# Head norm on the centred numerators, scaled on VectorE from PSUM, and masked keys loaded by DMA

## Chip, core and metric

One core of a Trainium2 chip runs the kernel. The metric is the device time of one execution in microseconds (us). Engines: TensorE (PE), VectorE (DVE), ScalarE (ACT), GpSimd (POOL) and SyncE (SP), whose queue issues the loads and stores. PEld is PE's weight load.

## What is computed

Eight batches of 256 tokens of width 128 pass one attention layer of the mLSTM kind, whose keys and values are both the context, and then a mixture-of-experts feed-forward.

```python
log_f_cum = jnp.cumsum(jax.nn.log_sigmoid(fg), axis=-1)
log_D = jnp.where(ltr, log_fg_mat + ig[:, :, None, :], -jnp.inf)
D = jnp.exp(log_D - max_log_D)
C = (qh @ kh.T) / sqrt(dh) * D                    # 8 heads of 16
normalizer = jnp.maximum(jnp.abs(jnp.sum(C, -1)), jnp.exp(-max_log_D))
h = C / (normalizer + 1e-6) @ vh
h_norm = (h - h.mean(-1)) / jnp.sqrt(h.var(-1) + 1e-5) * norm_w
x = x + h_norm
x = x + ffn(_layernorm(x))                        # 2 shared, 16 routed experts, top 4
```

With numerator n (C times v) and denominator d, h is n / d. So h_norm is (n - mean n) / sqrt(var n + 1e-5 d squared), and d needn't be divided by. The changed kernel uses this.

## The kernel before

The work of a batch is split into two units of four heads, 16 units u in all. The loop over slots v = 0 to 15 handles unit v on DVE, unit v + 1 on PE ahead of it. A pair of batches has four slots, i = v // 4 and r = v % 4. Each engine has its own program, written out in slot order; engines meet by semaphores alone, and an engine that waits holds up everything behind in its program.

In a slot PE does exponents(v + 1), in even slots make_state, in odd slots from 3 turn_heads(v - 3) and turn_heads(v - 2), then in r = 1 gates, then heads(v - 1) and products(v + 1), then turn_queries (r = 0) or turn_rows (r = 3), and the router's products. ACT takes the exponents through Exp into D (decay), POOL cuts D's upper triangle (causal), and DVE multiplies it with the products in PSUM into C (weigh, L1124). pQK, pE and pT are single: products(v + 1) waits until C of unit v is made.

The head norm of batch b runs so. heads (L838 to L843) leaves numerators and the row sums, which come from a column of ones in vx, transposed in pH; take_heads (ACT, L567) copies them into hT; turn_heads (PE, L854) transposes them back into pT, four transposes per batch. In slot 2b + 3 DVE makes the denominator (normalizers, L1143 to L1151) and then h, its sum and the centred hc (centre_heads, L1157 to L1164); ACT squares hc (L571). In slot 2b + 4 DVE sums the squares (head_variance, L1172), ACT makes hrstd by Ln and Exp (head_rstd, L577 and L580) as one of the last things of its slot, behind first_norm and take_queries (r = 0) or high_rows and row_factors (r = 2), and in slot 10 also take_x2. In slot 2b + 5 POOL multiplies hc by hrstd and by norm_w and adds x (finish, L402 to L412). The next batch's turn_heads may write pT when h is out of it (N_SCALED).

gate_rows (DVE, L1072 to L1095) makes once per pair the log-gate rows Gst and Mst, which exponents waits for, and FM and negc for ACT's row factors.

Keys are needed with the other head of each pair of heads zeroed, since a block of 32 partitions holds two heads. split_keys (POOL, L385) multiplies ctxT by a parity column, two operations of 128x512 per pair.

From slot 16 on the experts run: up, spread_gate (L903), ACT's gelu, weigh_experts on DVE, down. Slot 16 is the join: last heads and turns, logits(1), turn_gate(0).

## Time and profile before

| | |
|---|---|
| median of 3 runs | 177.68 us (177.46 to 179.74) |
| the profiled execution | 180.08 us |
| its span in the profile | 178.3 us |
| mean granted PE clock | 0.971 |

The span is what the profile's times count, from the first to the last instruction; the execution is 1.8 us longer. The profiled execution lies 2.4 us above the median. Slots 0 to 15 fill the span to about 101 us, the experts the rest. Two lines of the page, each digit a fortieth of the span, tenths of busy time:

```profile
PE   6589689989798897987997996999998899999992
DVE  1626753599679995899879997871427844534421
```

### The profile page before, as it was taken

Reading aid. Unit: us, or ns where it says so; the run is one execution under the profiler, and the core shown is the slowest. Engines: PE = TensorE matmul, PEld = TensorE weight load, DVE = VectorE, ACT = ScalarE, POOL = GpSimd, SP = SyncE. Lnnn points to the kernel's source line nnn. Section 1 sums busy time; section 2 is a strip of 40 time slices with the busy share of each in tenths; the row PEclk is TensorE's granted clock in tenths of the full one; section 3 lists DMA queues with packets and bytes.
Section 4 is the critical chain, followed back from the end, with each engine's and each line's share of the span. In section 5 each row is a group of like instructions: output and inputs, shape, how many; then the busy total and the mean of one; then the engine's idle time right before and its main releaser. Section 6 shows DMA issues by size and latency. Waiting matters only on the chain.

```text
span 178.3 us, 3405 instructions
## 1 busy us (share of the span) xinstructions
PE 157.7 (88%) x1127; PEld 113.6 (64%) x1127; DVE 116.1 (65%) x336; ACT 111.9 (63%) x236; POOL 110.0 (62%) x108
## 2 busy tenths in 40 slices
PE   6589689989798897987997996999998899999992
PEld 3134576767666766656775764768785778888850
DVE  1626753599679995899879997871427844534421
ACT  2325654855667648876764548577799877766711
POOL 5190396022279190894999827986976578776820
PEclk9969956999999999999999999999999999999999
DMA  4899000000000000000000000000000000220022
GB/s 164 244 351 325 12 0 4 2 0 4 2 0 4 0 4 0 0 0 6 2 4 0 0 2 0 6 0 0 0 4 0 0 0 0 61 63 0 0 59 59
DMA packets 7376, 6.14 MB, mean 34 GB/s; under 512 B 320, under 2 KB 6464, under 8 KB 7360
## 3 DMA queue, kind: packets, MB, share of 16 engines
q1 hardware_dynamic: 7216, 5.38, 10.0%
q10 hardware_dynamic: 144, 0.56, 0.8%
q8 instruction: 9, 0.15, 0.3%
q14 instruction: 7, 0.06, 0.1%
HBM read 4.88 MB, written 1.05 MB: 33 GB/s over the span
## 4 chain that ended last, share of the span: by engine, by line
PE 47%; POOL 16%; DVE 16%; issue 9%; ACT 8%; DMA 3%; DVEq 0%; ACTq 0%; POOLq 0%
POOL D L393 5%; PE pQK L903 4%; POOL keys L385 3%; PE pE L920 3%; DVE C L1124 3%; PE pE L922 3%; PE pE L921 3%; DMA x_sb<-x 3%; PE pQK L808 2%; PE pH L948 2%; PE pH L753 2%; PE pH L946 2%; POOL y L407 2%; PE pH L950 2%; PE pH L949 2%
## 5 line engine op out<-in xcount | busy, mean ns | idle before, releaser
L1256 DVE TENSOR_TENSOR spares<-pQK,spares 128x512 f32<-128x512 f32 x32 | 22.0, 689 | 25.8 <-PE pQK L903 14.4
L393 POOL TENSOR_SCALAR_AFFINE_SELECT D<-D 128x1024 f32<-128x1024 f32 x16 | 18.1, 1130 | 33.3 <-ACT D L560 33.3
L1124 DVE TENSOR_TENSOR C<-pQK,D 128x1024 f32<-128x1024 f32 x16 | 19.4, 1214 | 9.0 <-PE pQK L808 5.6
L645 ACT ACTIVATE sel<-spares 128x512 fp32r<-128x512 f32 x29 | 18.3, 630 | 6.1 <-DVE spares L1256 5.2
L808 PE MATMUL pQK<-qT,keys 32*128 32x128 f32 x256 | 19.5, 292 | 1.8 <-DVE C L1124 1.1
L808 PEld LDWEIGHTS pQK<-qT,keys 32*128 32x128 f32 x256 | 16.5, 194 | 6.0 <-issue 6.0
L560 ACT ACTIVATE D<-pE 128x1024 f32<-128x1024 f32 x16 | 16.2, 1013 | 3.4 <-PE pE L789 3.4
L385 POOL TENSOR_SCALAR keys<-ctxT,parity 128x512 f32<-128x512 f32 x8 | 14.2, 1779 | 5.2 <-DVE parity L1282 5.2
L448 POOL TENSOR_TENSOR Mst<-spares,sel 128x512 fp32r<-128x512 f32 x10 | 13.0, 1296 | 6.6 <-ACT sel L645 6.6
L785 PE MATMUL pE<-sel,Gst 128*128 128x256 f32 x64 | 12.2, 315 | 3.0 <-DVE Gst L1087 2.8
L635 ACT ACTIVATE spares<-pE 128x512 f32<-128x512 f32 x24 | 14.1, 589 | 0.0
L448 POOL TENSOR_TENSOR Gst<-spares,sel 128x512 fp32r<-128x512 f32 x10 | 12.9, 1295 | 1.2 <-ACT sel L645 1.2
L903 PE MATMUL pQK<-gateT,esel 128*128 128x512 f32 x32 | 12.7, 396 | 0.9 <-DVE gateT L1245 0.9
L448 POOL TENSOR_TENSOR sel<-spares,sel 128x512 fp32r<-128x512 f32 x9 | 11.7, 1297 | 1.8 <-ACT sel L645 1.8
L920 PE MATMUL pE<-x2hi,up_hi 128*128 128x512 f32 x24 | 11.2, 468 | 1.3 <-ACT spares L635 1.3
L785 PEld LDWEIGHTS pE<-sel,Gst 128*128 128x128 f32 x64 | 9.0, 197 | 5.2 <-DVE Gst L1087 4.3
L789 PE MATMUL pE<-Mst,sel 128*128 128x256 f32 x64 | 10.8, 292 | 0.4 <-DVE Mst L1091 0.4
L567 ACT ACTIVATE hT<-pH 128x256 f32<-128x256 f32 x16 | 6.1, 379 | 6.1 <-PE pH L843 6.0
L789 PEld LDWEIGHTS pE<-Mst,sel 128*128 128x128 f32 x64 | 9.1, 197 | 0.6 <-DVE Mst L1091 0.6
L922 PE MATMUL pE<-x2hi,up_lo 128*128 128x512 f32 x24 | 9.5, 395 | 0.0
L921 PE MATMUL pE<-x2lo,up_hi 128*128 128x512 f32 x24 | 9.5, 394 | 0.0
L437 POOL TENSOR_TENSOR x2lo<-x2T,x2hi 128x512 fp32r<-128x512 f32 x4 | 5.1, 1272 | 6.8 <-ACT x2hi L603 6.8
(177 smaller groups left out, 397.2 us busy)
## 6 DMA issues: line engine op xcount, KB each, us to landing
x_sb<-x SPq DMA_DIRECT2D x4, 256.0 KB, 7.5
ctxT<-ctx_cols SPq DMA_DIRECT2D x4, 256.0 KB, 7.8
ctx_sb<-ctx_rows SPq DMA_DIRECT2D x4, 256.0 KB, 7.1
out<-spares SPq DMA_DIRECT2D x3, 256.0 KB, 2.3
up_sb<-up_w SPq DMA_DIRECT2D x1, 576.0 KB, 6.9
down_sb<-down_w SPq DMA_DIRECT2D x1, 576.0 KB, 7.3
cst<-consts ACTq DMA_DIRECT2D x1, 544.5 KB, 4.3
out<-spares SPq DMA_DIRECT2D x2, 128.0 KB, 1.9
```

Of the source, the lines that this page charges most:

```text
L385: last = nc.gpsimd.tensor_scalar(keys[:, e, cols], ctxT[:, cols], parity[:, e:e + 1], None, ALU.mult)
L393: nc.gpsimd.affine_select(out=d, in_=d, pattern=[[0, UHEADS * TILES], [1, P]], compare_op=ALU.is_ge, fill=0.0, base=0, channel_multiplier= ...
L448: nc.gpsimd.tensor_tensor(gact_lo[n % 3], gact[n % 4], gact_hi[n % 3].bitcast(F32), ALU.subtract).then_inc(gact_lo_ready, 1)
L560: nc.scalar.activation(D[:, u % 2, :, :, :].rearrange("p h k s -> p (h k s)"), pE[:, :, :, :].rearrange("p h k s -> p (h k s)"), ACT.Exp). ...
L645: nc.scalar.activation(gact_hi[n % 3], gact[n % 4], ACT.Copy).then_inc(gact_hi_ready, 1)
L785: nc.tensor.matmul(pE[:, 2 * half:2 * half + 2, k, :], Gst[:, i % 2, k * P:(k + 1) * P], sel[:, r:r + 2, :], start=(k == 0), stop=False, s ...
L789: last = nc.tensor.matmul(pE[:, j, :, :], sel[:, bb * HEADS + q * UHEADS + j, :], Mst[:, i % 2, :], start=False, stop=True, skip_group_che ...
L808: last = nc.tensor.matmul(pQK[:, 2 * group + e, k, :], keys[rows, e, a + k * P:a + (k + 1) * P], qT[rows, i % 2, t:t + P], start=True, sto ...
L903: nc.tensor.matmul(spread_bank(n), esel[:, 2 * c:2 * c + 2, :].rearrange("p e n -> p (e n)"), gateT[:, g * PTOK:(g + 1) * PTOK], start=Tru ...
L920: nc.tensor.matmul(up_bank(n), up_hi[:, w], x2hi[:, t], start=True, stop=False)
L1124: nc.vector.tensor_tensor(C[:, u % 2, :, :, :].rearrange(flat), pQK[:, :, :, :].rearrange(flat), D[:, u % 2, :, :, :].rearrange(flat), ALU ...
L1256: nc.vector.tensor_tensor(gact[n % 4], spread_bank(n), act[n % 4], ALU.mult).then_inc(gact_ready, 1)
```

## The change

Four things are changed.

1. turn_heads no longer transposes: it multiplies hT by a matrix `centre` (identity less 1/16 over each head's 16 columns; the column of sums passes unchanged), so that pT holds centred numerators. `centre` is made once by two DVE operations.
2. normalizers ends at the maximum. square_heads squares the numerators straight from pT and puts eps times d squared into a 17th column of hsq, by a second ACT operation of 16 columns; head_variance sums 17 columns. centre_heads is gone.
3. scale_heads, new on DVE, multiplies pT by hrstd into y1. It stands at the end of even slots 4 to 14, in slot 16 and, for the last batch, in slot 18. turn_heads of the next batch waits for it (heads_scaled). POOL's finish drops its first operation and moves up from odd to even slots, since y1 is now double. In slot 16 logits(1) moves ahead of the turns on PE, and router_differences(1) ahead of the norm on DVE.
4. Keys: POOL zeroes `keys` by two memsets, and SP loads each head's 16 rows from HBM into its place, eight DMAs of 32 KB per pair. split_keys and the parity column are gone.

```diff
@@ -50,7 +51,7 @@
-N_NEG, N_MAX, N_EPS, N_INV, N_SCALED, N_SUM, N_CENTRED, N_VAR, NORM_STEPS = 1, 2, 3, 4, 5, 6, 7, 8, 8
+N_NEG, N_MAX, N_VAR, NORM_STEPS = 1, 2, 3, 3
 R_SUM, R_TOP, R_INV, R_CUT, R_REST, R_PROB, ROUTER_STEPS = 1, 2, 3, 4, 5, 6, 6
...
@@ -343,11 +340,23 @@
-            for i in range(3):
-                load_pair(i)
+            def load_keys(i):
+
+                sp.wait_ge(keys_zeroed, min(i, 1) + 1)
+                cols = slice(i * PTOK, (i + 1) * PTOK)
+                for head in range(HEADS):
+                    rows = slice(head * HD, (head + 1) * HD)
+                    sp.dma_start(keys[rows, head % 2, cols], ctx_cols[rows, cols]).then_inc(keys_loaded[i], 16)
+
+            load_pair(0)
+            load_keys(0)
+            load_pair(1)
+            load_keys(1)
             sp.dma_start(up_sb[:, :], up_w).then_inc(weights_loaded, 16)
             sp.dma_start(down_sb[:, :, :], down_w).then_inc(weights_loaded, 16)
-            load_pair(3)
+            for i in range(2, PAIRS):
+                load_pair(i)
+                load_keys(i)
...
@@ -375,17 +384,6 @@
-            def split_keys(i):
-
-                pool.wait_ge(ctxT_loaded[i], 16)
-                if i == 0:
-                    pool.wait_ge(parity_ready, 1)
-                cols = slice(i * PTOK, (i + 1) * PTOK)
-                for e in range(2):
-                    last = nc.gpsimd.tensor_scalar(keys[:, e, cols], ctxT[:, cols], parity[:, e:e + 1], None,
-                                                   ALU.mult)
-                last.then_inc(keys_ready, 1)
-
             def causal(u):
...
@@ -396,18 +394,14 @@
-                pool.wait_ge(hrstd_ready, b + 1)
+                pool.wait_ge(heads_scaled, b + 1)
                 if b:
                     pool.wait_ge(x1_ready, b)
-                nc.gpsimd.tensor_tensor(y1[:, :, :], hc[:, b % 2, :, :],
-                                        hrstd[:, b % 2, :].unsqueeze(2).to_broadcast([P, 16, HD]),
-                                        ALU.mult).then_inc(out_steps, 1)
-                pool.wait_ge(out_steps, 2 * b + 1)
                 w = const("normw").unsqueeze(1).to_broadcast([P, TILES, DIM])
                 nc.gpsimd.tensor_tensor(y2[:, :, :].rearrange("p (k h) d -> p k (h d)", k=TILES),
-                                        y1[:, :, :].rearrange("p (k h) d -> p k (h d)", k=TILES), w,
+                                        y1[:, b % 2, :, :].rearrange("p (k h) d -> p k (h d)", k=TILES), w,
                                         ALU.mult).then_inc(out_steps, 1)
-                pool.wait_ge(out_steps, 2 * b + 2)
+                pool.wait_ge(out_steps, b + 1)
                 t = slice(2 * b, 2 * b + 2)
...
@@ -415,7 +409,7 @@
                 pool.wait_ge(norm_steps, NORM_STEPS * BATCH)
-                nc.gpsimd.tensor_scalar(hln[:, LAST % 2, :], hvar[:, LAST % 2, :], 1.0 / HD, EPS_HEAD, ALU.mult, ALU.add
+                nc.gpsimd.tensor_scalar(hln[:, LAST % 2, :], hvar[:, LAST % 2, :], 1.0 / HD, None, ALU.mult
                                         ).then_inc(last_head_var, 1)
...
@@ -448,17 +442,17 @@
+            nc.gpsimd.memset(keys[:, :, 0:PTOK], 0.0).then_inc(keys_zeroed, 1)
             nc.gpsimd.memset(Gst[:, :, :].bitcast(F32), 0.0)
...
             nc.gpsimd.memset(vx[:, :, :, :, HD:HD + 1], 1.0).then_inc(vx_zeroed, 1)
-            split_keys(0)
+            nc.gpsimd.memset(keys[:, :, PTOK:], 0.0).then_inc(keys_zeroed, 1)
             values(0)
...
             values(1)
-            split_keys(1)
             for v in range(SLOTS):
...
@@ -467,14 +461,14 @@
                     finish(LAST - 1)
+                if v == UNITS:
+                    last_head_rstd()
                 if v == LAST_FINISH:
-                    last_head_rstd()
                     finish(LAST)
-                if v % 2 == 1 and 5 <= v < UNITS:
-                    finish((v - 5) // 2)
+                if v % 2 == 0 and 4 <= v < UNITS:
+                    finish((v - 4) // 2)
                 if r == 1 and 1 <= i and i + 1 < PAIRS:
                     values(i + 1)
-                    split_keys(i + 1)
                 for j in range(PAIRS):
...
@@ -567,15 +561,16 @@
             def square_heads(b):
-                act_e.wait_ge(norm_steps, NORM_STEPS * b + N_CENTRED)
-                nc.scalar.activation(hsq[:, :, :], hc[:, b % 2, :, :], ACT.Square).then_inc(squared, 1)
+                act_e.wait_ge(norm_steps, NORM_STEPS * b + N_MAX)
+                nc.scalar.activation(hsq[:, :, 0:HD], pT[:, :].rearrange("p (n v) -> p n v", v=VW)[:, :, 0:HD], ACT.Square)
+                nc.scalar.activation(hsq[:, :, HD], nrm2[:, :], ACT.Square, scale=(HD * EPS_HEAD) ** 0.5,
+                                     bias=eps_den[:, :]).then_inc(squared, 1)
             def head_rstd(b):
-                act_e.wait_ge(norm_steps, NORM_STEPS * (b + 1))
+                act_e.wait_ge(norm_steps, NORM_STEPS * b + N_VAR)
                 if b >= 2:
-                    act_e.wait_ge(x1_ready, b - 1)
-                nc.scalar.activation(hln[:, b % 2, :], hvar[:, b % 2, :], ACT.Ln, bias=eps_head[:, :], scale=1.0 / HD
-                                     ).then_inc(rstd_steps, 1)
+                    act_e.wait_ge(heads_scaled, b - 1)
+                nc.scalar.activation(hln[:, b % 2, :], hvar[:, b % 2, :], ACT.Ln, scale=1.0 / HD).then_inc(rstd_steps, 1)
                 act_e.wait_ge(rstd_steps, b + 1)
...
@@ -669,9 +664,8 @@
+                    head_rstd(LAST - 1)
                     take_heads(v - 1)
-                    square_heads(LAST - 1)
-                    head_rstd(LAST - 1)
                     router_exp(1)
...
@@ -684,6 +678,8 @@
                     take_heads(v - 1)
+                if v % 2 == 1 and 3 <= v < UNITS:
+                    square_heads((v - 3) // 2)
                 if r == 0 and i + 1 < PAIRS:
...
@@ -702,8 +698,6 @@
                     first_rstd(i + 2)
-                if v % 2 == 1 and 3 <= v < UNITS - 1:
-                    square_heads((v - 3) // 2)
                 for j in range(2, PAIRS):
...
@@ -795,7 +789,7 @@
                 pe.wait_ge(qT_ready, i + 1)
-                pe.wait_ge(keys_ready, i + 1)
+                pe.wait_ge(keys_loaded[i], 16 * HEADS)
                 if u:
...
@@ -847,11 +841,14 @@
                 pe.wait_ge(hT_ready, u + 1)
+                if u == 0:
+                    pe.wait_ge(dve_consts, 3)
                 if q == 0 and b:
-                    pe.wait_ge(norm_steps, NORM_STEPS * (b - 1) + N_SCALED)
+                    pe.wait_ge(heads_scaled, b)
                 for k in range(TILES):
                     a = k * 256 + q * P
-                    last = nc.tensor.transpose(pT[:, a:a + P], hT[:, u % 2, k * P:(k + 1) * P], ident)
+                    last = nc.tensor.matmul(pT[:, a:a + P], hT[:, u % 2, k * P:(k + 1) * P], centre[:, :],
+                                            start=True, stop=True)
                 last.then_inc(h_in_psum, 1)
...
@@ -939,7 +936,8 @@
                     pe.wait_ge(hT_ready, UNITS)
-                    pe.wait_ge(norm_steps, NORM_STEPS * LAST + N_SCALED)
+                    if g % 2:
+                        pe.wait_ge(heads_scaled, BATCH)
                     if g >= 2:
...
@@ -1018,9 +1016,9 @@
                 if n == 0:
+                    logits(1)
                     turn_heads(UNITS - 2)
                     turn_heads(UNITS - 1)
-                    logits(1)
                     up(1)
...
@@ -1100,9 +1098,9 @@
                                         qT[:, i % 2, :].rearrange("p (b s) -> p b s", b=2)[:, :, P:SEQ], ALU.mult)
-                nc.vector.tensor_copy(tokq[:, i % 2, :, :],
-                                      pS[:, 256:384].rearrange("p (k c) -> p k c", k=TILES)[:, :, 0:48]
-                                      ).then_inc(rows_read, 1)
+                nc.vector.tensor_scalar(tokq[:, i % 2, :, :],
+                                        pS[:, 256:384].rearrange("p (k c) -> p k c", k=TILES)[:, :, 0:48],
+                                        DEN_MOST, None, ALU.min).then_inc(rows_read, 1)
...
@@ -1137,7 +1135,8 @@
                 dve.wait_ge(h_in_psum, 2 * b + 2)
-
+                if b:
+                    dve.wait_ge(squared, b)
                 nrm_rows = nrm[:, :].rearrange("p (k h) -> p k h", k=TILES)
...
@@ -1145,31 +1144,22 @@
                                         ALU.max).then_inc(norm_steps, 1)
-                dve.wait_ge(norm_steps, base + N_MAX)
-                nc.vector.tensor_scalar(nrm3[:, :], nrm2[:, :], EPS_NORMALIZER, None, ALU.add).then_inc(norm_steps, 1)
-                dve.wait_ge(norm_steps, base + N_EPS)
-                nc.vector.reciprocal(rinv[:, :], nrm3[:, :]).then_inc(norm_steps, 1)
-
-            def centre_heads(b):
-                base = NORM_STEPS * b
-                hp = pT[:, :].rearrange("p (n v) -> p n v", v=VW)
-                dve.wait_ge(norm_steps, base + N_INV)
-                nc.vector.tensor_tensor(h[:, :, :], hp[:, :, 0:HD], rinv[:, :].unsqueeze(2).to_broadcast([P, 16, HD]),
-                                        ALU.mult).then_inc(norm_steps, 1)
-                dve.wait_ge(norm_steps, base + N_SCALED)
-                nc.vector.tensor_reduce(hsum[:, :], h[:, :, :], AX.X, ALU.add).then_inc(norm_steps, 1)
-                dve.wait_ge(norm_steps, base + N_SUM)
+
+            def head_variance(b):
+
+                dve.wait_ge(squared, b + 1)
+                if b >= 2:
+                    dve.wait_ge(hrstd_ready, b - 1)
+                nc.vector.tensor_reduce(hvar[:, b % 2, :], hsq[:, :, :], AX.X, ALU.add).then_inc(norm_steps, 1)
+
+            def scale_heads(b):
+                dve.wait_ge(hrstd_ready, b + 1)
                 if b >= 2:
                     dve.wait_ge(x1_ready, b - 1)
-                nc.vector.scalar_tensor_tensor(out=hc[:, b % 2, :, :],
-                                               in0=hsum[:, :].unsqueeze(2).to_broadcast([P, 16, HD]),
-                                               scalar=-1.0 / HD, in1=h[:, :, :], op0=ALU.mult,
-                                               op1=ALU.add).then_inc(norm_steps, 1)
-
-            def head_variance(b):
-
-                dve.wait_ge(squared, b + 1)
-                nc.vector.tensor_reduce(hvar[:, b % 2, :], hsq[:, :, :], AX.X, ALU.add).then_inc(norm_steps, 1)
+                hp = pT[:, :].rearrange("p (n v) -> p n v", v=VW)
+                nc.vector.tensor_tensor(y1[:, b % 2, :, :], hp[:, :, 0:HD],
+                                        hrstd[:, b % 2, :].unsqueeze(2).to_broadcast([P, 16, HD]), ALU.mult
+                                        ).then_inc(heads_scaled, 1)
...
@@ -1279,12 +1269,16 @@
             dve.wait_ge(consts_loaded, 16)
-            nc.vector.tensor_reduce(parity[:, :], const("blockmask").rearrange(
-                "p (a e v) -> p e a v", e=2, v=VW)[:, :, :, 0], AX.X, ALU.add).then_inc(parity_ready, 1)
             nc.vector.tensor_tensor(gwc[:, :, :].rearrange("p b c -> p (b c)"), const("gwk"), const("gwv"), ALU.add)
...
                                     ALU.mult).then_inc(dve_consts, 1)
+            mid = ident.rearrange("p (a v) -> p a v", v=VW)
+            to = centre[:, :].rearrange("p (a v) -> p a v", v=VW)
+            nc.vector.tensor_copy(to[:, :, HD:], mid[:, :, HD:])
+            nc.vector.scalar_tensor_tensor(
+                out=to[:, :, 0:HD], in0=const("blockmask").rearrange("p (a e v) -> p a e v", e=2, v=VW)[:, :, 0, 0:HD],
+                scalar=-1.0 / HD, in1=mid[:, :, 0:HD], op0=ALU.mult, op1=ALU.add).then_inc(dve_consts, 1)
             nc.vector.tensor_copy(sel[:, :, :], const("selcol").unsqueeze(2).to_broadcast([P, ROWS, P]))
...
@@ -1302,9 +1296,9 @@
                     head_variance(LAST - 1)
+                    router_differences(1)
+                    scale_heads(LAST - 1)
                     normalizers(LAST)
-                    router_differences(1)
-                    centre_heads(LAST)
                     low_gate(0)
...
@@ -1328,7 +1322,6 @@
                     normalizers((v - 3) // 2)
-                    centre_heads((v - 3) // 2)
                 for j in range(LATE):
...
@@ -1338,6 +1331,10 @@
                     first_stats(i + 2)
+                if v % 2 == 0 and 4 <= v < UNITS:
+                    scale_heads((v - 4) // 2)
+                if v == LAST_FINISH:
+                    scale_heads(LAST)
                 for j in range(PAIRS):
```

## Rows read from the trace of the kernel before

**Rows 1.** The page's first part: busy time, share of the span and instructions.
```profile
PE 157.7 (88%) x1127; PEld 113.6 (64%) x1127; DVE 116.1 (65%) x336; ACT 111.9 (63%) x236; POOL 110.0 (62%) x108
```

**Rows 2.** Waits of PE: line, releaser, us in total, times, longest.
```profile
PE pE L785 <- DVE Gst L1087: 2.8, 4, 1.3
...
PE pH L818 <- DVE vw L1115: 1.6, 3, 1.3
...
PE pQK L808 <- DVE C L1124: 1.1, 3, 0.4
```

**Rows 3.** Groups by line: shapes xcount | busy us, mean ns | idle before.
```profile
L385 POOL TENSOR_SCALAR keys<-ctxT,parity 128x512 f32<-128x512 f32 x8 | 14.2, 1779 | 5.2 <-DVE parity L1282 5.2
...
L1164 DVE SCALAR_TENSOR_TENSOR hc<-hsum,h 128x256 f32<-128x256 f32 x8 | 5.5, 690 | 0.3
...
L1157 DVE TENSOR_TENSOR h<-pT,rinv 128x256 f32<-128x256 f32 x8 | 3.4, 422 | 0.2
L1160 DVE TENSOR_REDUCE hsum<-h 128x16 f32<-128x256 f32 x8 | 3.4, 420 | 0.3
...
L1151 DVE RECIPROCAL rinv<-nrm 128x16 f32<-128x16 f32 x8 | 2.0, 253 | 0.3
```

**Rows 4.** Groups by line, two PE operations; one of them in time order.
```profile
L840 PE MATMUL pH<-qdec,state 128*128 128x128 f32 x32 | 7.8, 326 | 0.0
...
L854 PE MATMUL pT<-cst,hT 128*128 128x128 f32 x32 | 5.1, 276 | 0.1
...
65.35 0.49 PE L840 MATMUL pH<-qdec,state 128*128 128x128 f32 x2
```

**Rows 5.** Timeline (start us, us, engine, line, operation): rstd and turns, slots 4 to 15.
```profile
48.76 0.60 PE L854 MATMUL pT<-cst,hT 128*128 128x128 f32 x4
48.84 0.22 ACT L580 ACTIVATE hrstd<-hln 128x16 f32<-128x16 f32 x1
...
59.55 0.60 PE L854 MATMUL pT<-cst,hT 128*128 128x128 f32 x4
...
60.79 0.22 ACT L580 ACTIVATE hrstd<-hln 128x16 f32<-128x16 f32 x1
...
69.67 0.60 PE L854 MATMUL pT<-cst,hT 128*128 128x128 f32 x4
69.75 0.22 ACT L580 ACTIVATE hrstd<-hln 128x16 f32<-128x16 f32 x1
...
80.94 0.60 PE L854 MATMUL pT<-cst,hT 128*128 128x128 f32 x4
...
84.05 0.22 ACT L580 ACTIVATE hrstd<-hln 128x16 f32<-128x16 f32 x1
...
99.72 0.22 ACT L580 ACTIVATE hrstd<-hln 128x16 f32<-128x16 f32 x1
...
100.26 0.60 PE L854 MATMUL pT<-cst,hT 128*128 128x128 f32 x4
```

**Rows 6.** Timeline of DVE: two-input operations of gate_rows beside busy POOL.
```profile
57.26 1.18 DVE L1087 TENSOR_TENSOR Gst<-Grow,Gst 16x256 fp32r<-16x256 f32 x1
...
79.27 1.03 DVE L1091 SCALAR_TENSOR_TENSOR Mst<-Mrow,Mst 16x256 fp32r<-16x256 f32 x1
80.33 1.19 DVE L1094 TENSOR_TENSOR FM<-Frow,Mrow 16x256 f32<-16x256 f32 x1
```

**Rows 7.** Timeline of DVE and PE: the last C and the first spread_gate.
```profile
100.64 1.21 DVE L1124 TENSOR_TENSOR C<-pQK,D 128x1024 f32<-128x1024 f32 x1
...
109.69 0.50 PE L903 MATMUL pQK<-gateT,esel 128*128 128x512 f32 x1 [0.94 <-DVE gateT L1245]
```

**Rows 8.** Windows (granted clock third from the end), products at both levels.
```profile
23.00:24.00 1.00, 0.56 (x5) 0.49 (x6) 1.00 (x5) 0.69 (x3) 1.00 (x1) 0.50 0.00 0
...
23.54 2.07 PE L808 MATMUL pQK<-qT,keys 32*128 32x128 f32 x16 [0.43 <-DVE C L1124]
...
61.22 1.16 PE L808 MATMUL pQK<-qT,keys 32*128 32x128 f32 x16
```

21 lines of the change are left out of this document (9 added, 12 removed).

## Prediction

> **What bounds the kernel now.** I read the page first. TensorE (PE) is busy 88% of the span and VectorE (DVE) 65% [rows 1]. An average doesn't say which stage a change meets, so I read PE's waits next. The longest that concern this change are few: 2.8 us for the gate rows, 1.6 us for the weighted values, 1.1 us for C [rows 2]. None of their single waits is over 1.3 us. So relieving DVE can return a few microseconds at most, and only where PE really waits. Third came the order of time in the attention stage (slots 0 to 15). It is a chain in which PE runs nearly without a gap and hands over to DVE once in four slots (gate rows). The question for each edit is therefore: does it lengthen PE's own program, and what does PE wait for behind it?
>
> **The change, part by part.** The sum is made against the profiled execution, 180.1 us.
>
> *DVE.* Gone per batch are the reciprocal (0.25 us) and nrm3 of the same 16 columns, h and hsum (0.42 each) and hc (0.69) [rows 3]; the scaling from PSUM comes in, of h's shape, about 0.42. That is 1.6 us of DVE work for each of eight batches. In slots 3 to 11 these operations lie beside PE's heads and products, and their end is not what PE waits for, so I cost them at nothing there. In slot 13 they stand before the weighted values, for which PE waits 1.3 us at the longest [rows 2]: 1.3 us comes back.
>
> *ACT.* The square reads PSUM as soon as the maximum is known, and a second one of 16 columns is added, about the 0.22 us of the rstd [rows 5]. ACT has room for it, save in slots 9 and 10, where the softplus, the extra square, decay, x2hat and the gate rows' copy follow each other; there I add 0.7 us (0 to 1).
>
> *The turn of the heads on PE.* A transpose is recorded once: 32 records for 32 [rows 4]. An fp32 matmul is recorded twice: L840 is issued once in each of 16 units and has 32 records [rows 4]. Each turn pair (four transposes, one batch) becomes four matmuls, eight records in place of four. Four transposes take 0.60 us, one of them 0.28 [rows 4, 5], so starts lie 0.11 us apart; two records of L840, fp32 and 128 columns wide, take 0.49, one of them 0.33, so they start 0.16 us apart, and as an upper end I take 0.2 [rows 4]. Eight records then cost 4 x 0.11 = 0.44 us more than four by the first pitch, up to 7 x 0.2 + 0.33 - 0.60 = 1.1 by the last. I take 0.5, nearer to the transposes, whose shape, place and operands are the same: 8 x 0.5 = +4.0 (3.5 to 9). The turn stands in PE's program ahead of heads and products, so none of it is hidden. The Trainium skill (TensorE: Matmul & The Clock Gate, Terms) says that the transpose mode is 4x faster for fp32. By that rule a pair would grow by three times its 0.44 us, 1.3 us, and the eight by 10; the two records of a matmul speak for a factor of two.
>
> *pT is held longer.* This is the largest term. Before, the next batch's turn waits for h, which DVE makes long before. Now it waits for scale_heads of the batch before, in the slot just before, and that waits for ACT's rstd, which stands last in ACT's slot: behind first_norm and take_queries in slots 4 and 8, behind the row factors in 6, behind row factors and take_x2 in 10. None of these moves. So I set the end of the rstd, plus 0.46 us for the scaling, against the start of the turn [rows 5]:
> slot 4/5: 49.06 + 0.46 - 48.76 = 0.8;
> slot 6/7: 61.01 + 0.46 - 59.55 = 1.9;
> slot 8/9: 69.97 + 0.46 - 69.67 = 0.8;
> slot 10/11: 84.27 + 0.46 - 80.94 = 3.8;
> slot 14/15: 99.94 + 0.46 - 100.26 = 0.1.
> In slot 12 the rstd is early. Together +7.4 us. Queued behind the waiting scaling on DVE is weigh of the next slot, and PE's products of the slot after wait for that; queued behind the waiting turn on PE are gates, heads and products. They wait side by side, so the larger counts, not the sum. In slot 14 also route_b, route_c and C(15) stand behind the scaling.
>
> *Keys by DMA.* POOL loses eight operations, 14.2 us [rows 3], and y1. In the attention stage POOL is not what PE waits for, and in the start the gate rows come later than the first keys. What does return is DVE time: two-input operations ran long beside POOL, Gst 1.18 us in slot 6, Mst 1.03 and FM 1.19 us in slot 10 [rows 6], where I take 0.42 as undisturbed, h's length [rows 3]. That is 0.8 us in slot 6 and 0.6 + 0.8 in slot 10, all ahead of the row factors and so on the new chain: -2.2 (-3 to 0: POOL's other work may meet DVE instead). The Trainium skill (SBUF — State Buffer, Who interferes with whom) says that a DVE instruction with two SBUF inputs contends with a GpSimd one that reads SBUF, and one with a single SBUF input doesn't. The long Gst agrees; by it the new scaling, which reads PSUM, is never held up.
> On SP 32 issues of 32 KB come in, eight of them ahead of pair 1's loads. They are hidden: products(0) comes behind gates(0), later pairs are wanted tens of microseconds on. If the first were late it would cost what it is late, 0 to 2 us. The two memsets of keys on POOL stand where POOL waited. The constants' two extra DVE operations lie in DVE's wait for the gates.
>
> *Slot 16.* From C(15) to the first spread_gate there are 9.05 us [rows 7]. Logits(1) moves ahead of the turns, but the turns now wait for scale(6), behind rdif(1), which needs logits(1), which needs take_heads(15) behind head_rstd(6) and take_x2(1). The serial chain norm, squares, copies, rstd, logits, differences, scale, turn, up, gate turn takes the place of one that ran in parallel. I take +1.0 (-1 to +2.5). In the experts stage nothing changes but scale(7), for which weigh_experts(3) waits; its down product comes microseconds later, so 0.
>
> *The clock.* The granted clock was 0.50, the lower level, 1.2 GHz, in one stretch after several PE gaps [rows 8]; products took 2.07 us there and 1.16 at the full level. Before, none of PE's gaps after 30 us brought it down. The new ones are about 2 us (slot 7) and 3 us (slot 11), with 2 to 3 us in two parts in slot 16. I take one fall, +2.0 (0 to 6: three of them). The Trainium skill (TensorE: Matmul & The Clock Gate, HAM oscillation) tells of kernels whose waits throw the clock back each time; the row agrees that gaps can do so.
>
> Sum: 4.0 + 7.4 + 0.7 + 1.0 + 2.0 - 1.3 - 2.2 = +11.6 us, so some 191.7 us where the profiled execution took 180.1. The median of the runs shown is 2.4 us below that execution, so against it I say 177.7 + 11.6, 189 us.
>
> **Rivals.** (a) *The waits compound*: eight records at the upper pitch (+4 more), or the clock falling in slots 7, 11 and 16 (+4 more): 193 to 197 us. For it speak the 0.49 us of L840 and the low stretch in the start. (b) *The waits are mostly hidden*: if PE's lateness gives ACT and DVE time to catch up, only the longer turns and half of the waits stay: 177.7 + 4.0 + 3.7 - 3.5 + 1.0 = 183 us. Against it: the rstd follows take_heads and take_queries, which PE itself feeds, so it moves with PE. (c) *DVE's relief decides*: this is the faster side. If DVE were what paces the stage, as its nearly full slices suggest, 13 us less of its work would shrink all of PE's waits for it; those are 5.5 us [rows 2]. Less the 4 us of longer turns, that leaves 176 us, or 172 if the turns cost nothing. It decides only if turn_heads never waits for the scaling, which the times of the rstd exclude for slot 11. (d) *Nothing to speak of*: the parts cancel, 176 to 181 us.
>
> **Numbers.** Forecast 0.63, (a) 0.15, (b) 0.12, (c) 0.05, (d) 0.05. Under 2% nothing can be told from no change here. Slower by over 2% means above 181.2 us: the forecast, (a), and nearly all of (b), 0.88; within 2%, 0.07; faster, 0.05. Range 182 to 195 us: from (b)'s lower side to the middle of (a).
>
> **What would show it.** Right: PE's idle before L854's successor (the centring matmul) released by DVE's scaling, the longest near 3 us in slot 11; 64 records of it where there were 32; DVE idle before the scaling, released by ACT's rstd, in slots 4, 6, 8 and 10; DVE's busy time down some 13 us or more and PE's share of the span down; spread_gate's first record some 9 us later. Wrong: turns that start right after the exponents; a span below 180; a clock of 1.00 throughout would take 2 us off; Gst and FM still above 1 us would say that contention only moved.

## The result, and the profile after

The changed kernel takes 198.33 us (median of 4 runs, 197.97 to 202.46), where the kernel before took 178.71 us on the same chip: a ratio of 1.1075, 95% interval 1.1007 to 1.1143. It is slower, as forecast, but by some 20 us where 11.6 were forecast, and outside the range of 182 to 195 us. The profiled execution took 197.97 us, its span 196.2 us (before 180.1 and 178.3). Ratios leave out executions that took clearly longer than the fastest of the same kernel, nearly all at a lower granted clock, and since the profiles of early_scale, after_turned, wait_filled and keys_only are of such executions, sizes are not taken from those four profiles alone.

The page's first part, and the granted clock in 40 slices of 4.9 us, in tenths of full speed:

```profile
PE 169.4 (86%) x1159; PEld 122.2 (62%) x1159; DVE 101.8 (52%) x305; ACT 112.7 (57%) x244; POOL 93.0 (47%) x94
...
PEclk9969699999996999996699975996999999999999
```

DVE lost 14.3 us and POOL 17 us of work [rows 1], and the kernel is 18 us longer: their work was not what set its time. Behind the start, six slices of the second line show a dip; the profile of the kernel before had none between 30 us and its end. Waits (line, releaser, us in total, times, longest), of PE and of what feeds it:

```profile
POOL y L401 <- DVE y L1160: 24.0, 8, 5.4
...
DVE y L1160 <- ACT hrstd L575: 13.1, 6, 3.7
...
PE pT L850 <- DVE y L1160: 7.5, 6, 2.8
...
POOL hln L412 <- DVE hvar L1153: 6.4, 1, 6.4
...
PE pS L737 <- ACT xhat L502: 4.5, 4, 1.8
...
ACT x2hat L586 <- DVE shift L1182: 4.1, 1, 4.1
```

Line 850 is the turn of the heads, line 1160 the scaling from PSUM, line 575 ACT's rstd. PE's turn now waits for the scaling, and that for ACT's rstd, as the prediction had it. The group of the turns, and then their timeline, one row for a pair with the wait ahead in brackets:

```profile
L850 PE MATMUL pT<-centre,hT 128*128 128x128 f32 x64 | 11.5, 337 | 7.5 <-DVE y L1160 7.5
```
```profile
36.52 1.05 PE L850 MATMUL pT<-centre,hT 128*128 128x128 f32 x8
...
47.86 1.13 PE L850 MATMUL pT<-centre,hT 128*128 128x128 f32 x8 [0.64 <-DVE y L1160]
...
60.88 2.04 PE L850 MATMUL pT<-centre,hT 128*128 128x128 f32 x8 [1.95 <-DVE y L1160]
...
73.62 1.13 PE L850 MATMUL pT<-centre,hT 128*128 128x128 f32 x8 [0.63 <-DVE y L1160]
...
87.84 1.91 PE L850 MATMUL pT<-centre,hT 128*128 128x128 f32 x8 [2.81 <-DVE y L1160]
...
100.53 1.05 PE L850 MATMUL pT<-centre,hT 128*128 128x128 f32 x8
...
108.76 1.13 PE L850 MATMUL pT<-centre,hT 128*128 128x128 f32 x8 [0.51 <-DVE y L1160]
...
116.15 2.04 PE L850 MATMUL pT<-centre,hT 128*128 128x128 f32 x8 [1.00 <-DVE y L1160]
```

At full clock a pair of turns takes 1.05 us where four transposes took 0.60 [rows 5]; behind the long waits it takes 2 us, and the clock is down there. Windows of PE (busy us and instructions, then granted clock, DMA share, GB/s):

```profile
61.00:64.00 3.00, 3.00 (x18) 0.50 0.00 0
...
88.00:91.00 3.00, 3.00 (x20) 0.50 0.00 0
95.00:98.00 3.00, 3.00 (x20) 0.50 0.00 0
...
116.00:122.00 6.00, 5.74 (x19) 0.50 0.00 0
...
132.50:135.50 3.00, 3.00 (x6) 0.50 0.00 0
```

All at the lower level, 1.2 GHz. Added up in windows of half a microsecond from 20 us on, PE spends 23.6 us there, in the kernel before 6.8. The third of the stretches (from 94.8 us) has no wait of PE ahead of it since the turn at 87.84. The last is in the experts stage, where nothing was expected. There, POOL, DVE and PE in order of time:

```profile
124.02 0.28 POOL L412 TENSOR_SCALAR hln<-hvar 128x16 f32<-128x16 f32 x1 [6.40 <-DVE hvar L1153]
124.38 2.94 POOL L415 TENSOR_TENSOR hrstd<-hln,power 128x16 f32<-128x16 f32 x1
127.30 0.23 POOL L422 TENSOR_SCALAR logvar<-mv 128x4 f32<-128x4 f32 x1
127.62 1.03 POOL L424 TENSOR_TENSOR rstd<-logvar,power 128x4 f32<-128x4 f32 x1
...
128.68 0.16 DVE L1182 SCALAR_TENSOR_TENSOR shift<-mv,rstd 128x4 f32<-128x4 f32 x1 [3.66 <-POOL rstd L424]
...
130.31 0.47 PE L900 MATMUL pQK<-gateT,esel 128*128 128x512 f32 x1 [2.68 <-DVE spares L1246]
```

The change issues last_head_rstd() in slot 16; before the change it stood in slot 18. So on POOL it now stands ahead of second_rstd_late(2) of slot 17. POOL waits 6.4 us for hvar(7), takes 2.9 us for the power, and only then does the rstd of the second norm. The shift on DVE waits for it, weigh_experts(2) is queued behind the shift, and PE's spread_gate waits for that.

Where the 17.9 us of span came from, cut at three marks (the starts of DVE's C(2) and C(15), the decayed products of units 2 and 15, and of PE's first spread_gate), in the profiled executions; "low" is time at the lower level of the clock:

| stretch | before | after | difference | forecast |
|---|---|---|---|---|
| start to C(2) | 33.1 | 30.9 | -2.3 | 0 |
| C(2) to C(15) | 67.5 | 79.4 | +11.9 (10.2 low) | +8.6 and 2.0 of clock |
| C(15) to first spread_gate | 9.05 | 11.5 | +2.4 (6.8 low) | +1.0 |
| first spread_gate to the end | 68.6 | 74.5 | +5.9 (3.4 low) | 0 |

### The profile page after: what moved, and what is told of

The parts are those of the page before. It is cut to its first block, busy times and chain, and to the rows that moved or that the text cites. A ratio compares the mean times of both kernels' runs of the same rounds, so it can differ in the third digit from the quotient of the medians.

```text
span 196.2 us, 3476 instructions
## 1 busy us (share of the span) xinstructions
PE 169.4 (86%) x1159; PEld 122.2 (62%) x1159; DVE 101.8 (52%) x305; ACT 112.7 (57%) x244; POOL 93.0 (47%) x94
## 3 DMA queue, kind: packets, MB, share of 16 engines
q1 hardware_dynamic: 8240, 6.43, 11.5%
HBM read 5.93 MB, written 1.05 MB: 36 GB/s over the span
## 4 chain that ended last, share of the span: by engine, by line
PE 60%; ACT 16%; DVE 11%; issue 7%; POOL 2%; DMA 2%; DVEq 0%; ACTq 0%; POOLq 0%
PE pT L850 5%; PE pQK L802 4%; PE pQK L900 3%; PE pE L779 3%; ACT xhat L502 3%; PE pE L917 3%; PE pE L919 2%; PE pE L918 2%; PE pH L834 2%; PE pE L783 2%; DMA x_sb<-x 2%; PE pH L747 2%; PE pH L751 2%; PE pH L832 2%; DVE Mrow L1081 2%
## 5 line engine op out<-in xcount | busy, mean ns | idle before, releaser
L802 PE MATMUL pQK<-qT,keys 32*128 32x128 f32 x256 | 19.0, 287 | 0.0
L802 PEld LDWEIGHTS pQK<-qT,keys 32*128 32x128 f32 x256 | 15.9, 190 | 4.4 <-issue 4.4
L850 PE MATMUL pT<-centre,hT 128*128 128x128 f32 x64 | 11.5, 337 | 7.5 <-DVE y L1160 7.5
L401 POOL TENSOR_TENSOR y<-y,cst 128x256 f32<-128x256 f32 x8 | 5.8, 728 | 24.0 <-DVE y L1160 24.0
L900 PE MATMUL pQK<-gateT,esel 128*128 128x512 f32 x32 | 13.2, 413 | 2.8 <-DVE spares L1246 2.7
L850 PEld LDWEIGHTS pT<-centre,hT 128*128 128x128 f32 x64 | 10.1, 239 | 8.5 <-issue 8.5
L917 PE MATMUL pE<-x2hi,up_hi 128*128 128x512 f32 x24 | 12.2, 508 | 1.4 <-ACT spares L630 1.3
L442 POOL TENSOR_TENSOR sel<-spares,sel 128x512 fp32r<-128x512 f32 x9 | 11.6, 1292 | 1.8 <-ACT sel L640 1.8
L1160 DVE TENSOR_TENSOR y<-pT,hrstd 128x256 f32<-128x256 f32 x8 | 3.4, 422 | 13.1 <-ACT hrstd L575 13.1
```

What stands on the lines that cost most here:

```text
L442: nc.gpsimd.tensor_tensor(gact_lo[n % 3], gact[n % 4], gact_hi[n % 3].bitcast(F32), ALU.subtract).then_inc(gact_lo_ready, 1)
L802: last = nc.tensor.matmul(pQK[:, 2 * group + e, k, :], keys[rows, e, a + k * P:a + (k + 1) * P], qT[rows, i % 2, t:t + P], start=True, sto ...
L850: last = nc.tensor.matmul(pT[:, a:a + P], hT[:, u % 2, k * P:(k + 1) * P], centre[:, :], start=True, stop=True)
L900: nc.tensor.matmul(spread_bank(n), esel[:, 2 * c:2 * c + 2, :].rearrange("p e n -> p (e n)"), gateT[:, g * PTOK:(g + 1) * PTOK], start=Tru ...
L917: nc.tensor.matmul(up_bank(n), up_hi[:, w], x2hi[:, t], start=True, stop=False)
```

## Experiments

Medians are of 4 to 10 runs each; the kernel before, beside them on each chip, had medians of 178.7 to 180.2 us. So a difference of a microsecond between two changed kernels that ran on different chips says little. The lengths of stretches and waits are of one profiled execution each.

**The order on POOL, in both kernels.** Pool_order takes it back in the changed kernel, before_pool_order puts it alone into the kernel before.

```diff
 # pool_order, against the changed kernel
-                if v == UNITS:
-                    last_head_rstd()
...
                         second_rstd_late(j)
+                if v == RSTD2[LATE]:
+                    last_head_rstd()
 # before_pool_order, against the kernel before
+                if v == UNITS:
+                    last_head_rstd()
                 if v == LAST_FINISH:
-                    last_head_rstd()
                     finish(LAST)
```

> The changed kernel with POOL's last_head_rstd() put behind second_rstd_late(2) in slot 17 instead of ahead of it in slot 16. Theory A (the queue on POOL): in the changed kernel POOL waits 6.4 us for hvar and then raises to a power for 2.9 us before it comes to RSTD2[2], so the shift of the third second norm waits 3.7 us, weigh_experts(2) stands behind it, and PE's spread_gate(2) waits 2.7 us and the clock falls for 3.2 us after it (132.4 to 135.6). So this kernel should lose that shift wait and that fall: 4 to 6 us less, some 193 us, with the waits before the turns (7.5 us) unchanged. Rival B (the time behind slot 16 is lost to the clock fall of slot 16 and to longer PE work, not to the order on POOL): 0 to 1 us less, and the low stretch in the experts stage stays.

> The kernel before with one step moved and nothing else: last_head_rstd() on POOL in slot 16 instead of slot 18, so ahead of second_rstd_late(2). Theory A (the order alone costs it): POOL waits for hvar(7), raises to a power for 2.9 us, and the shift of slot 17, weigh_experts(2) and spread_gate(2) come later, as in the changed kernel: 2.5 to 5 us slower, 181 to 184. Rival (it costs only together with the late hvar of the changed kernel): within 1 us of the kernel before.

Pool_order: 196.07 us, 2.3 less. From the first spread_gate to the end it takes 70.1 us instead of 74.5, so 4.4 came back where it was expected, but ahead of it, from 20 us on, the low time was 27 us instead of some 20. Its shift no longer waits, while the scaling waits 0.92 us for POOL; DVE in order of time:

```profile
126.58 0.15 DVE L1182 SCALAR_TENSOR_TENSOR shift<-mv,rstd 128x4 f32<-128x4 f32 x1
...
128.98 0.42 DVE L1160 TENSOR_TENSOR y<-pT,hrstd 128x256 f32<-128x256 f32 x1 [0.92 <-POOL hrstd L415]
```

Before_pool_order: 183.56 us against 179.32 in medians, ratio 1.018 (1.0078 to 1.0283), so rather 3 us, and 73.4 us from the first spread_gate to the end where the kernel before has 68.6. The same waits stand in its timelines of DVE and PE:

```profile
113.36 0.58 DVE L1193 SCALAR_TENSOR_TENSOR shift<-mv,rstd 128x4 f32<-128x4 f32 x1 [3.62 <-POOL rstd L430]
```
```profile
115.42 0.77 PE L904 MATMUL pQK<-gateT,esel 128*128 128x512 f32 x1 [3.10 <-DVE spares L1257]
```

The order alone costs it, without anything else of the change. The rival falls. The granted clock has something else to tell:

```profile
PEclk9969999999999999998799999789999999999999
```

Up to slot 16 this is the program of the kernel before, whose profile had full clock there from 30 us on; here a low stretch stands at 84 to 88 us. That no fall shows in one execution does not mean that the same gaps never go with one.

**Earlier release of pT; both moves.** Early_scale moves the chain behind the squares up in its even slot; both_moved has this and the order on POOL.

```diff
 # VectorE, even slots: hvar behind weigh, scaling behind mask_state
                     weigh(v)
+                if v % 2 == 0 and 4 <= v < UNITS:
+                    head_variance((v - 4) // 2)
...
                     mask_state(v // 2)
                 if v % 2 == 0 and 4 <= v < UNITS:
-                    head_variance((v - 4) // 2)
+                    scale_heads((v - 4) // 2)
 # ScalarE: head_rstd((v - 4) // 2) from the slot's end to right behind take_heads(v - 1)
```

> The changed kernel with the chain behind the squares moved up in its even slot: the variance right behind weigh, ACT's rstd right behind take_heads, the scaling right behind mask_state. Theory A (PE waits at the turns because pT is released late, and each long wait is followed by a low clock): the five waits ahead of the turns of slots 5 to 15, 6.5 us together, go but for some tenths, and the low stretches at 61 and 88 us go with them (3.2 and 3.4 us long, each worth half of its length): 6.5 + 3.3 = about 10 us less, some 188 us. Rival B (the waits at the turns only take the place of waits further on, as those before Gst, keys or C): PE's waits move to other rows and the time falls by less than 3 us. The order on POOL is left as it was, so the 3.7 us wait of the shift stays.

> The changed kernel with both moves of the runs before: POOL's order of slot 17 and the earlier variance, rstd and scaling in the even slots. Theory A: the two savings lie in different stages and add up: 5.3 and 2.3 us below 198.3, some 190.5 to 191, and what is left above the kernel before (12 us) is the turns (4), slot 16 and the clock. The distance from the first weigh_experts to the end falls to 68 to 69 us, as in the run with POOL's order alone. Rival: the clock takes it back, under 6 us in all.

Early_scale: 193.02 us, 5.3 less, not 10. The waits of the turns fell from 7.5 us to

```profile
PE pT L850 <- DVE y L1160: 1.5, 2, 1.0
```

but the clock did not recover: granted 0.929 to 0.937 in three runs and 0.912 in the profiled one, which took 195.94 us, like the changed kernel's 0.93 in three and 0.915 in one. Windows of its PE (columns as above) show stretches at the lower level around 60, 84 and from 89 to 99 us:

```profile
59.00:62.00 3.00, 3.00 (x14) 0.50 0.00 0
83.00:86.00 3.00, 3.00 (x16) 0.51 0.00 0
89.50:99.50 10.00, 10.00 (x60) 0.50 0.01 2
```

Right ahead of the first stands a wait of 1.24 us for the gate rows, of a kind that the kernel before also has (up to 1.3 us [rows 2]) without a fall. So the 6 us of waits that went returned 5.3 us, the falls don't belong to the turns' waits alone, and my coupling of the two was too simple. Both_moved: 189.21 us, 9.1 less than the changed kernel, somewhat more than the sum of the two (7.6).

**The clock by itself.** Filler puts dummy matmuls into the waits ahead of the turns, filler_order also has the order on POOL, and all_filled is both_moved with dummies in the waits that it still has.

```diff
+            def fill(bank, count):
+                for _ in range(count):
+                    nc.tensor.matmul(bank[:, 0:2 * P], sel[:, 0, :], sel[:, 0:2, :], start=True, stop=True)
...
+                    pe.wait_ge(hT_ready, v - 1)
+                    fill(pH[1], FILL.get(v, 0))     # filler: {5: 4, 7: 15, 9: 4, 11: 21, 15: 3}, and 7 in slot 16
                     turn_heads(v - 3)
```

> The changed kernel with dummy matmuls (128x256 against sel, their result read by nobody) put on PE ahead of the turns, as many as fill the waits there: 4, 15, 4, 21 and 3 in slots 5, 7, 9, 11 and 15, and 7 in slot 16. The output stays the reference's. Theory A2 (the clock falls because PE stood still at the turns): with the same waits filled, the low stretches after slots 7, 11 and 16 go, about 13 us at half clock, and the time falls by 5 to 7 us, to 191 to 193. Rival E (the falls do not hang on those waits: early_scale, which had none of them in slots 5 to 15, kept as many low stretches): the granted clock stays within 0.92 to 0.94 and the time within 1 us of 198.

> The changed kernel with both of the things that the prediction had left out taken away and none of those that it priced: the dummy matmuls that fill the waits at the turns (alone: 198.3 to 193.3), and POOL's order of slot 17 (alone: 4.3 us less from the first weigh_experts to the end, 2.3 us less in all). If the miss is the sum of a clock that falls and of the order on POOL, this kernel takes what the prediction said, 189 us, give or take 1.5; the waits in which the dummy matmuls stand are still there. If something else was missed as well, it stays at 191 or more.

> The changed kernel with both moves (189.2 us, clock 0.94) and dummy matmuls in the waits that are left on PE in slots 3, 7, 11, 15 and 16 (0.4 to 1.25 us each). Theory A2: with no wait of over 0.5 us but for the two on xhat the low stretches at 58, 89 and 109 us go, the clock rises to 0.96 or more, and the time falls by 4 to 5 us to 184 to 185.5. Rival E (falls come whatever stands in the waits): clock 0.94, 189.

Filler: 193.33 us, 5.0 less, with the granted clock at 0.956 to 0.963. Dummies stand in the place of the wait, and from 30 us to near the end the clock is full (timeline of PE, then windows):

```profile
61.17 1.95 PE L843 MATMUL pH<-sel 128*128 128x256 f32 x15
63.28 1.13 PE L856 MATMUL pT<-centre,hT 128*128 128x128 f32 x8 [0.16 <-DVE y L1170]
...
60.00:90.00 30.00, 27.83 (x274) 1.00 0.00 1
90.00:120.00 30.00, 27.68 (x279) 1.00 0.01 2
```

The three stretches from C(2) on take 75.2, 9.6 and 72.8 us, against 79.4, 11.5 and 74.5 in the changed kernel: the clock cost 4.2, 1.9 and 1.7 us, 7.8 in all. (The whole gained less, since the start took 33.3 us instead of 30.9, with more low time in it.) PE still reaches its turns as late as before; what differs is the clock. In the experts stage filler has no dummies, and the wait of 2.7 us for weigh_experts(2) is still there, but this time without a fall behind it. So the 1.7 us are what the fall costs, and not a gain that dummies made there. Filler_order: 190.45 us against the 189 forecast, within what was expected. Its program is that of filler but for POOL's order from slot 16 on, and yet its granted clock has two low stretches:

```profile
PEclk9999659999999999999789996999999999999998
```

The first begins at 92.2 us, where PE had not waited over 0.3 us since 83; it lies in the same exponents as the one from 94.8 us in the changed kernel. Dummies in the waits make falls rarer and do not exclude them. All_filled: 184.65 us with 0.961 to 0.979; C(2) to C(15) takes 70.8 us at full clock, 3.3 more than in the kernel before, where the seven pairs of turns in it make 3.2 at 0.46 each.

**The turns by themselves.** Turns_only is the kernel before with matmuls against the identity for its transposes; after_turned and all_filled_turned are the changed kernel and all_filled with the transposes back. These two leave out the centring of the heads, so they don't compute the reference's output and serve for times alone.

```diff
-                    last = nc.tensor.transpose(pT[:, a:a + P], hT[:, u % 2, k * P:(k + 1) * P], ident)
+                    last = nc.tensor.matmul(pT[:, a:a + P], hT[:, u % 2, k * P:(k + 1) * P], ident,
+                                            start=True, stop=True)
```

> The kernel before with its 64 half-head transposes (32 turns of two) done as fp32 matmuls against the identity, the same values, with nothing else changed. Theory A (a turn is priced by the row): 8 pairs of slots at 0.46 to 0.5 us more, so +3.7 to +4.0 us, 182.4 to 182.7 against 178.7. Rival C (PE has slack at the turns, in the waits behind them): under +1.5 us. Rival D (it takes the clock down in one more place): +6 us or more.

> The changed kernel with plain transposes of the heads in place of the matmul against the centring matrix; the centring of the heads is left out of the computation, all else is as in the changed kernel. Theory A (PE's turns are on the path): 0.46 us for each of 8 pairs, 3.7 us, some 194 to 195. Rival C (while PE waits for pT anyway the turns cost nothing): under 1.5 us less. Rival D (the matmul turns draw the clock down, as turns_only, which showed a fall at 61 us that the kernel before did not): 6 us less or more, and the granted clock up from 0.93 to 0.95 or more.

> The run all_filled with plain transposes in place of the matmul against the centring matrix (the centring is left out of the computation). It prices the turns where no wait for pT is left and the clock is held: theory A says 0.46 us for each of 8 pairs, 3.7 us less than all_filled. Rival F: the transposes let the clock fall, as in the run of the changed kernel with transposes (201.2 us, clock 0.89 to 0.90 in its undisturbed runs), and the time is equal or longer, with the clock at 0.95 or less.

Turns_only: 183.91 us against 179.79, +4.1, ratio 1.0271 (1.0123 to 1.0418), clock 0.943 to 0.969. Of this, C(2) to C(15) takes 3.0 us with one low stretch in it, so some of the 4.1 is clock. After_turned was the surprise: with less work for PE it is not faster than the changed kernel. It took 201.23 us, ratio to the kernel before 1.121 (1.1097 to 1.1323), where the changed kernel has 1.1075 (1.1007 to 1.1143); the intervals overlap, so that it is slower is likely and not shown. Its granted clock is lower in every run, 0.888 to 0.904 in three where the changed kernel had 0.93. The row of the granted clock is of its fourth and longest run (207.22 us, 0.849):

```profile
PEclk9999589999995569965555558896999999999999
```

This run stays long at the lower level, where the changed kernel has short dips. All_filled_turned, with the waits filled, has 183.43 us, 1.2 less than all_filled instead of 3.7; it has one low stretch at 68 to 72 us that all_filled does not have, and from C(2) to C(15) takes 69.6 us against 70.8. That the turns are worth 0.46 us for a pair rests on the rows; that taking them out returns as much was not seen.

**The late release by itself.** Wait_only lets the kernel before wait at its turns for the rstd of the batch before, wait_filled has dummies in those waits, wait_turns has matmul turns.

```diff
                     pe.wait_ge(norm_steps, NORM_STEPS * (b - 1) + N_SCALED)
+                    pe.wait_ge(hrstd_ready, b)
```

> The kernel before with one added wait: the turns of a pair of half-heads also wait for hrstd of the pair before (for the end of its rstd, where the changed kernel waits for the scaling 0.46 us behind it). From the kernel before, end of rstd less start of turn: 0.3, 1.4, 0.3 and 3.3 us in slots 5, 7, 9 and 11, about nothing in 13 and 15, and up to 1 us in slot 16: 5 to 6.5 us of waits. Theory A2 (long waits on PE also let the clock fall, which the kernel before did not do between 30 and 179 us): over 7.5 us slower, 187 to 190, with the clock at 0.95 or less. Rival (a wait costs its length and no more; the falls of the changed kernel come of its other parts): 5 to 6.5 us, 184.5 to 186, clock 0.97.

> The run wait_only with dummy matmuls (3, 11, 3 and 25 of 128x256 in slots 5, 7, 9 and 11) in the added waits. Theory A2: the waits stay, the falls behind slots 7 and 11 go: 5 to 6 us above the kernel before, some 185, and 2 to 4 us less than wait_only, clock 0.97 or more. Rival: no difference to wait_only.

> The kernel before with the added wait for hrstd at the turns (wait_only, 197.3 us, clock 0.878 to 0.902) and its turns as fp32 matmuls against the identity (turns_only, +4.2 us by itself). Theory G (matmul turns keep the clock up where transposes do not): the low stretches behind slots 7 and 11 shrink from 17 us each to a few us, as in the changed kernel, the clock is 0.92 or more, and the time is no more than that of wait_only, 192 to 197, though PE has 4 us more to do. Rival (the prices add): 197.3 + 4.2 = 201.5 us with the clock below 0.90.

Wait_only: 197.29 us against 180.17, ratio 1.0943 (1.0867 to 1.1019). One added wait makes nearly as large a loss as the whole change, with nothing more to compute. Its timeline of PE has three such waits, 6.8 us in all; the windows show two long low stretches around the first two:

```profile
60.47 1.08 PE L855 MATMUL pT<-cst,hT 128*128 128x128 f32 x4 [1.45 <-ACT hrstd L580]
...
90.82 1.08 PE L855 MATMUL pT<-cst,hT 128*128 128x128 f32 x4 [2.05 <-ACT hrstd L580]
...
120.15 0.93 PE L855 MATMUL pT<-cst,hT 128*128 128x128 f32 x4 [3.26 <-ACT hrstd L580]
```
```profile
49.00:58.00 9.00, 7.88 (x87) 1.00 0.01 2
59.00:76.00 17.00, 15.53 (x101) 0.50 0.00 1
76.00:86.00 10.00, 9.17 (x96) 1.00 0.00 0
86.50:103.50 17.00, 14.95 (x90) 0.51 0.01 2
```

Each lasts 17 us, and each begins before the turn's own wait has begun, around a wait of 1.1 us for the gate rows: the first at 58.9 us, where the turn waits from 59.0 on, the second at 86.2 us, where it waits from 88.8 on. The row of PE with the gate rows' wait of slot 11:

```profile
86.32 1.22 PE L785 MATMUL pE<-sel,Gst 128*128 128x256 f32 x4 [1.13 <-DVE Gst L1088]
```

So the added waits did not start these two falls. That they kept the clock down behind them fits the length of the stretches, and no run separates it. A shorter fall, from 45.3 us, stands even ahead of all of them. C(2) to C(15) takes 82.9 us, 15.4 more than before, while the two waits in it are 3.5. Wait_filled: 190.18 us, 7 less, and each of its runs is below each of wait_only's (196.47 at the least), but they scatter from 186.87 to 192.85, so it gives the direction and no size. Wait_turns: 199.86 us with the clock at 0.882 to 0.921 and low stretches of 13.7 us instead of 17. So the low time from 20 us on is somewhat shorter with matmul turns (31 us against 44, one profile each), which would pay for part of their 4 us; they don't hold the clock up by themselves, and theory G stands at most in part.

**Keys by DMA.** Keys_only has this part of the change in the kernel before, keys_filled adds dummies.

```diff
-                for e in range(2):
-                    last = nc.gpsimd.tensor_scalar(keys[:, e, cols], ctxT[:, cols], parity[:, e:e + 1], None,
-                                                   ALU.mult)
...
+                for head in range(HEADS):
+                    rows = slice(head * HD, (head + 1) * HD)
+                    sp.dma_start(keys[rows, head % 2, cols], ctx_cols[rows, cols]).then_inc(keys_loaded[i], 16)
```

> The kernel before with its masked keys by DMA (POOL's eight multiplications and the parity row gone, two memsets in their place), and nothing else changed. Theory A: the first products start some 0.5 us earlier and the low stretch of the start is shorter, C(2) starts 2.3 us earlier as in the changed kernel, and the gate rows of slots 6 and 10, no longer beside POOL's multiplications, take 0.5 and 1.4 us less: together 3 to 4 us less, 175 us. Rival B (the gain at the start came of the other edits): 1.5 to 2 us less. Rival C (the DMA loads disturb others): no gain.

> The kernel before with keys by DMA (179.2 us, clock 0.95 to 0.977) and dummy matmuls in PE's waits of the start (erow, 1.04 us), of slots 3, 7 and 11 (Gst) and of slot 14 (vw, 1.28 us). Theory A2: the DMA keys saved 2 to 3 us of work and waits that the clock took back, 17 us at half clock against 7 in the kernel before; with the waits filled the clock is 0.985 or more and the time 174.5 to 176.5, under that of the kernel before. Rival: the keys by DMA are worth nothing, 178 to 179 with the clock up.

Keys_only: 179.15 us against 179.79, ratio 0.999 (0.9925 to 1.0056). The contention went as foreseen; DVE in order of time, where the first row took 1.18 us before and the last two 1.03 and 1.19 [rows 6]:

```profile
58.02 0.41 DVE L1086 TENSOR_TENSOR Gst<-Grow,Gst 16x256 fp32r<-16x256 f32 x1
...
80.10 0.42 DVE L1090 SCALAR_TENSOR_TENSOR Mst<-Mrow,Mst 16x256 fp32r<-16x256 f32 x1
80.55 0.41 DVE L1093 TENSOR_TENSOR FM<-Frow,Mrow 16x256 f32<-16x256 f32 x1
```

C(2) to C(15) is 1.0 us shorter, with part of a low stretch in it. The total doesn't move, and keys_filled (179.38 us, ratio 1.0001, 0.9946 to 1.0057) doesn't show the hidden gain that I expected from it: its granted clock was 0.952 to 0.99. Its profile has full clock from C(2) to C(15) and takes 66.5 us there, so the keys by DMA are worth 1.0 us in this stage. The earlier start is not from the keys: C(2) stands at 30.5 us in before_pool_order, whose keys POOL masks, and at 33.6 us in keys_only. It goes with how long the clock is low in the start. No version tried beats the kernel before.

## Why the prediction was right or wrong

- **Turns as matmul, +4.0: right.** 64 records; from the start of a pair to the start of the next operation 0.99 us where transposes had 0.53, so +0.46 each and 3.7 for eight. The Trainium skill (TensorE: Matmul & The Clock Gate, Terms) calls the transpose mode 4x faster for fp32; the estimate made from it was 10 us. The rows show less than a factor of two.
- **pT held longer, +7.4: right.** Waits of 0.64, 1.95, 0.63, 2.81 and 0.51 us in slots 5, 7, 9, 11 and 15: 6.5. (The 1.00 in slot 16 belongs to that slot's term.) Slot 11 had 2.8 where 3.8 was forecast; the gate rows ahead of it were 1.2 us shorter, which is the next term's gain.
- **vw -1.3, contention -2.2: the first right, the second too large.** PE no longer waits for vw. Gst, Mst and FM went back to 0.42 us, while Mrow just ahead of them took 1.46 in slots 6 and 10, where before it had 0.68 and 1.06; so contention partly moved. From the start of Frow to that of negc the gate rows went from 4.2 to 4.0 us in slot 6 and from 5.4 to 4.2 in slot 10, 1.4 in all for 2.2 forecast, and keys_filled shows 1.0 for the whole stage. Without the clock the stage C(2) to C(15) grew by 7.6 us (filler's 75.2 less 67.5), against 8.6 forecast, so the sum of these terms was 1.0 too high.
- **"Before, none of PE's gaps after 30 us brought it down. ... I take one fall, +2.0": this step failed.** The changed kernel has five low stretches behind the start, one of them double, and the comparison with filler puts their cost at 4.2 + 1.9 + 1.7 = 7.8 us instead of 2.0. I had named slots 7, 11 and 16, and set three falls aside as the end of a range. "None of PE's gaps brought it down" was read from one execution; before_pool_order has a low stretch in the same program. The Trainium skill (TensorE: Matmul & The Clock Gate, HAM oscillation) tells of a matmul kernel whose clock is thrown back at every wait; that rule deserved more weight. The runs agree with it in part: 3.5 us of added waits came with 37 us at the lower level in wait_only's stage from C(2) to C(15), but some falls began ahead of the wait (wait_only) or with none near (the changed kernel, filler_order).
- **"In the experts stage nothing changes but scale(7) ... so 0": this step failed.** I followed scale(7) and not the move of last_head_rstd() on POOL, past second_rstd_late(2). It cost 4.4 us of the changed kernel (74.5 against 70.1) and 4.8 of the kernel before (73.4 against 68.6), a fall behind it included in both: filler and filler_order, both at full clock there up to the last microsecond, differ by 2.7. Of the +5.9, 1.5 is left, in which the scaling waits 0.92 us for POOL.
- **Slot 16, +1.0: half of it, but for the clock.** 9.6 us with the waits filled, against 9.05: +0.5; the 1.9 above it are the clock's.
- **The base.** I carried the 2.4 us between the profiled execution and the median over to the changed kernel. They were the clock of one execution: all through these runs the kernel before took 177.4 to 178.0 us at a granted clock of 0.98 to 0.99 and mostly 179.0 to 180.2 at 0.971. The changed kernel's median lies 0.4 above its own profiled execution. So some 2.8 of the 9 us by which the median was missed are this.

The sum, in spans: 7.6 (C(2) to C(15)) + 0.5 (slot 16) + 2.7 (POOL's order) + 1.5 (rest of the experts stage) + 7.8 (clock) - 2.3 (start) = 17.8, of 17.9 measured. Against the 11.6 forecast the clock is 5.8 too much and the experts stage 4.2, while the stage from C(2) is 1.0 and slot 16 0.5 below the forecast; the start's 2.3, a matter of its clock, are luck that hid part of the miss. Rival (a) came nearest, with its falls in slots 7, 11 and 16, but at 193 to 197 us it lacked POOL's order; its longer turns did not come. Rival (c) falls: with 14.3 us less work on DVE the kernel is slower.

Open: what starts a fall. A wait of 1.2 us for the gate rows goes with one in some executions and not in others, one of 2.7 us in the experts stage did in the changed kernel and not in filler, and two falls had no wait close ahead. Open too is why a low stretch lasts 3 to 4 us in the changed kernel and 17 in wait_only.

## What to carry to other kernels

A buffer that is released later is priced twice, once by the wait and once by time at the lower clock that may come with it, here some 6 us up to the first spread_gate; where the second is possible, take several falls as the likely case and not as the end of the range, and look at more than one execution before you say that a gap is harmless. When a step moves across a slot, list every queue that it passes and what stands behind it there: here one call, two slots earlier on POOL, was worth as much as all eight turns. Relieving engines that no long wait names gave nothing back here.

## What was not expected of the hardware

- Matmuls of 0.46 us more for a pair in place of transposes did not make the kernel with late turns slower: 198.3 against 201.2 us, with the clock higher (0.93 in three of four runs against 0.888 to 0.904). That the kind of instruction is the reason is not shown.
- Dummy matmuls in waits of 7.5 us in all, whose result nobody reads, went with 5.0 us less.
- A fall can come where PE has hardly waited: at 92.2 us in filler_order, with no wait over 0.3 us since 83.
- A microsecond at the lower level cost less than half a microsecond. From C(2) to the end the changed kernel has 20.4 us of it and is 7.8 us longer than filler, which has 0.6 there at the very end; from C(2) to C(15) wait_only has 37.5 us of it and is 11.9 us longer than the kernel before and its added waits. Part of PE's slower work probably lay beside waits for others.
